# A fused attention and transformer block: TensorE's order, one exponential a tile, and the place of a halo copy

## The edit

`PE_PLAN` has the scores of tiles 0 and 1 of group n + 2 six places later, behind the products of tile 1, where they stood ahead of masked tile 1. The masked scores of a tile are announced once for all 1024 columns instead of once for each half, TensorE waits once for the previous tile's exponential, and ScalarE takes one exponential of 128x1024 where it took two of 128x512; the counts of the semaphores follow. In the stream, ScalarE's `halo` for the next tile stands behind the exponentials and the turned probabilities of the current tile, where it stood ahead of them.

```diff
@@ -342,7 +342,7 @@
 
 
         SCORES, MASKED, WITH_V, SUMS = range(4)
-        PE_PLAN = ((MASKED, 0), (SUMS, 1), (SCORES, 0), (SCORES, 1), (MASKED, 1), (WITH_V, 0), (MASKED, 2), (WITH_V, 1), (MASKED, 3),
+        PE_PLAN = ((MASKED, 0), (SUMS, 1), (MASKED, 1), (WITH_V, 0), (MASKED, 2), (WITH_V, 1), (SCORES, 0), (SCORES, 1), (MASKED, 3),
                    (WITH_V, 2), (MASKED, 4), (WITH_V, 3), (SCORES, 2), (SUMS, 0), (SCORES, 3), (MASKED, 5), (WITH_V, 4),
                    (SCORES, 4), (MASKED, 6), (WITH_V, 5), (SCORES, 5), (SCORES, 6), (MASKED, 7), (WITH_V, 6),
                    (SCORES, 7), (WITH_V, 7))
@@ -363,15 +363,14 @@
         def masked_t(pe, n, j):
             i = QT * n + j
             pe.wait_ge(s_mk, i + 1)
-            for h in range(2):
-                if i >= 1:
-                    pe.wait_ge(s_ex, 2 * i + h - 1)
-                for c in range(4 * h, 4 * h + 4):
-                    out = ps[:, 4 * BANK + P * c:4 * BANK + P * (c + 1)]
-                    nc.tensor.matmul(out, ks[:, n % SLOTS, P * c:P * (c + 1)], qs[:, n % SLOTS, P * j:P * (j + 1)],
-                                     start=True, stop=False)
-                    mm = nc.tensor.matmul(out, drop[:, j, P * c:P * (c + 1)], M["minus_i"][:], start=False, stop=True)
-                mm.then_inc(s_st, 1)
+            if i >= 1:
+                pe.wait_ge(s_ex, i)
+            for c in range(KBLK):
+                out = ps[:, 4 * BANK + P * c:4 * BANK + P * (c + 1)]
+                nc.tensor.matmul(out, ks[:, n % SLOTS, P * c:P * (c + 1)], qs[:, n % SLOTS, P * j:P * (j + 1)],
+                                 start=True, stop=False)
+                mm = nc.tensor.matmul(out, drop[:, j, P * c:P * (c + 1)], M["minus_i"][:], start=False, stop=True)
+            mm.then_inc(s_st, 1)
 
         def pv(pe, n, j):
             i = QT * n + j
@@ -379,7 +378,7 @@
                 pe.wait_ge(s_vh, n + 1)
             if j % 4 == 0 and n >= 1:
                 pe.wait_ge(s_cx[j // 4], 2 * n)
-            pe.wait_ge(s_ex, 2 * i + 2)
+            pe.wait_ge(s_ex, i + 1)
             o = BANK * (6 + j // 4) + P * (j % 4)
             for c in range(KBLK):
                 lane = LANE * (c % 4)
@@ -433,10 +432,8 @@
             i = QT * n + j
             if i >= 2:
                 act.wait_ge(s_pv, i - 1)
-            for h in range(2):
-                act.wait_ge(s_st, 2 * i + h + 1)
-                nc.scalar.activation(ET[:, j % 2, 4 * h:4 * h + 4, :], ps[:, BANK * (4 + h):BANK * (5 + h)], ACT.Exp,
-                                     scale=EXP_SCALE).then_inc(s_ex, 1)
+            act.wait_ge(s_st, i + 1)
+            nc.scalar.activation(ET[:, j % 2, :, :], ps[:, BANK * 4:BANK * 6], ACT.Exp, scale=EXP_SCALE).then_inc(s_ex, 1)
 
         def products_out(act, n, half):
             act.wait_ge(s_pv, QT * n + 4 * half + 4)
@@ -550,7 +547,7 @@
         def dropped(dve, n, j):
             g = n % 2
             if n >= 1:
-                dve.wait_ge(s_st, 2 * (QT * (n - 1) + j) + 2)
+                dve.wait_ge(s_st, QT * (n - 1) + j + 1)
             V.tensor_scalar(drop[:, j, :], S[:, g, j, :], cut[:, g, j:j + 1].bitcast(F32), mx[:, n, j:j + 1],
                             ALU.is_lt, ALU.add).then_inc(s_mk, 1)
 
@@ -667,7 +664,7 @@
                     if n % HEADS == 0:
                         sp.wait_ge(M["parts"], 4 * (b + 1))
                     if n >= SLOTS:
-                        sp.wait_ge(s_st, 2 * QT * (n - SLOTS + 1))
+                        sp.wait_ge(s_st, QT * (n - SLOTS + 1))
                     head, tokens, ready = slice(HD * h, HD * (h + 1)), slice(T * b, T * (b + 1)), s_qk[n % SLOTS]
                     for i in range(SPLIT):
                         for k in range(SPLIT):
@@ -1550,8 +1547,6 @@
                     for d in range(PAIR):
                         if exists(u, d + 2):
                             squares(u, d + 2, 1)
-                        if exists(u, d + 1):
-                            halo(u, d + 1)
                         if exists(u, d + 3):
                             stage(u, d + 3)
                         if d == 0 and behind(u, 3) is not None:
@@ -1561,6 +1556,8 @@
                         if exists(u, d):
                             exps(u, d)
                             turned_out(PT_, u, d, lambda c: pt[:, c, :])
+                        if exists(u, d + 1):
+                            halo(u, d + 1)
                         if exists(u, d + 3):
                             squares(u, d + 3, 0)
                         if exists(u, d + 1):
```

## The computation

```python
k_top = max(1, int(TOP_K_RATIO * T))                    # 716
scores = jnp.einsum('bhqd,bhkd->bhqk', q, k) * D ** (-0.5)
topk_vals, topk_idx = jax.lax.top_k(scores, k_top)
sparse = jnp.full_like(scores, NEG_FILL)                # -10000
sparse = sparse.at[bi, hi, ti, topk_idx].set(topk_vals)
attn = jax.nn.softmax(sparse, axis=-1)
ctx = jnp.einsum('bhqk,bhkd->bhqd', attn, v)
...
for i in range(DEPTH):                                  # 6 layers
    x = attn_layer(shift_tokens(x), Wqkv[i], q_scale[i], k_scale[i], Wo[i]) + x
    x = ffn_layer(shift_tokens(x), ln_g[i], ln_b[i], W1[i], b1[i], W2[i], b2[i]) + x
...
x = x + attn_branch(xn) + ffn_branch(xn)
```

## Where the time went without the edit

| what | value |
|---|---|
| time, median of 3 (lowest to highest) | 3671.88 us (3668.37 to 3675.6) |
| the profiled execution: time, span | 3675.4 us, 3673.6 us |
| busy over the span | PE 75%, DVE 79%, ACT 81%, POOL 22% |
| 150 to 1700 us (top-k): busy | PE 942.01, DVE 1375.34, ACT 1388.94 us; granted PE clock 0.61 |
| 1750 to 3600 us (stream): busy | PE 1679.12, DVE 1381.78, ACT 1445.84 us; granted PE clock 1.00 |

### Profiler output for the unedited kernel

How to read it: one execution, slowest core, us unless ns; L and a number is a source line. 1 busy time by engine, 2 the same in 40 slices (tenths; PEclk the granted TensorE clock), 3 DMA queues, 4 the chain that set the end, 5 groups by cost and what they waited for, 6 DMA issues and landing times. The chain is left out here.

```text
span 3673.6 us, 109646 instructions
## 1 busy us (share of the span) xinstructions
PE 2771.0 (75%) x41202; PEld 1911.0 (52%) x41203; DVE 2912.4 (79%) x5796; ACT 2978.6 (81%) x5825; POOL 810.5 (22%) x576
## 2 busy tenths in 40 slices
PE   5356666665656656666899999999999999999986
PEld 3144444444444444453666666666666666666654
DVE  5899888889998998876777777777777777777773
ACT  4899999999999999955777777777777777777773
POOL 0000000000000000004434344343434434344340
PEclk7566556666666666568999999999999999999997
DMA  0000000000000000002222222222222222222220
GB/s 23 6 7 7 8 7 7 6 6 8 7 8 8 8 8 7 5 12 81 55 53 74 52 65 62 64 59 51 74 52 65 63 63 60 50 74 52 64 52 31
DMA packets 93508, 134.37 MB, mean 37 GB/s; under 512 B 32512, under 2 KB 34688, under 8 KB 92928
## 3 DMA queue, kind: packets, MB, share of 16 engines
q1 hardware_dynamic: 93312, 131.89, 14.6%
HBM read 20.62 MB, written 1.05 MB: 6 GB/s over the span
## 5 line engine op out<-in xcount | busy, mean ns | idle before, releaser
L423 ACT ACTIVATE junk_act<-scores,points 128x1024 bf16<-128x1024 f32 x512 | 581.0, 1138 | 21.1 <-DVE points L500 21.1
L358 PE MATMUL ps<-k_stack,q_stack 72*128 72x512 bf16 x512 | 229.2, 566 | 420.6 <-DMA k_stack<-k_parts 226.4
L371 PE MATMUL ps<-q_stack,k_stack 72*128 72x128 bf16 x2048 | 406.1, 286 | 177.9 <-ACT exps_t_a L438 174.1
L1506 ACT ACTIVATE exps_b<-ps,less_max,rnorm_q_scaled 128x64 f32<-128x64 f32 x1536 | 465.5, 443 | 6.2 <-DVE less_max L1666 4.7
L1185 POOL TENSOR_TENSOR k_cos<-k_normed,rotary_scaled 128x1024 f32<-128x1024 f32 x96 | 226.5, 2359 | 919.2 <-PE ps L1267 676.3
L373 PE MATMUL ps<-minus_ident,drops 128*128 128x128 bf16 x2048 | 409.4, 288 | 0.0
L371 PEld LDWEIGHTS ps<-q_stack,k_stack 72*128 72x128 bf16 x2048 | 273.5, 135 | 254.3 <-issue 238.9
L1248 PE MATMUL ps<-w_qkv,x_tile 128*128 128x512 f32 x768 | 383.8, 603 | 24.1 <-DMA w_o<-b_wo 16.3
L438 ACT ACTIVATE exps_t_a<-ps 128x512 f32<-128x512 f32 x512 | 282.0, 589 | 94.8 <-PE ps L373 94.8
L657 POOL COPY v_head<-v_a 128x64 f32<-128x64 f32 x32 | 7.6, 238 | 1552.4 <-PE ps L386 1525.4
L470 DVE TENSOR_SCALAR_CACHE_REDUCE scores<-ps 128x1024 f32<-128x1024 f32 x256 | 309.0, 1217 | 36.0 <-PE ps L358 35.7
(11 more groups left out here) (208 smaller groups left out, 6639.7 us busy)
## 6 DMA issues: line engine op xcount, KB each, us to landing
v_windows<-v_tok SPq DMA_DIRECT2D x1536, 64.0 KB
w_qkv<-b_wqkv SPq DMA_DIRECT2D x18, 512.0 KB, 3.6
q_stack<-q_parts SPq DMA_DIRECT2D x288, 16.0 KB
k_stack<-k_parts SPq DMA_DIRECT2D x288, 16.0 KB
w_o<-b_wo SPq DMA_DIRECT2D x6, 512.0 KB, 3.6
w<-b_w SPq DMA_DIRECT2D x6, 341.0 KB, 3.1
w<-b_w SPq DMA_DIRECT2D x6, 192.0 KB, 2.8
x<-x_t SPq DMA_DIRECT2D x1, 1024.0 KB, 5.0
```

Of the source, the lines that this page charges most:

```text
L358: mm = nc.tensor.matmul(ps[:, BANK * (2 * (j % 2) + h):BANK * (2 * (j % 2) + h + 1)], qs[:, n % SLOTS, P * j:P * (j + 1)], ks[:, n % SLOTS ...
L371: nc.tensor.matmul(out, ks[:, n % SLOTS, P * c:P * (c + 1)], qs[:, n % SLOTS, P * j:P * (j + 1)], start=True, stop=False)
L423: nc.scalar.activation(junk_a[:, j % 2, :], S[:, g, j, :], ACT.Sign, bias=at, accum_out=cnt[:, g, k, j:j + 1]).then_inc(s_ct, 1)
L1506: ins = nc.scalar.activation(pe_[:, h, :], ps[:, at:at + 2 * WIN], ACT.Exp, bias=less[:, h:h + 1], scale=rq[:, d % 2, h:h + 1])
```

## Forecast, written ahead of the run

It took the top-k stage to end with whichever of ScalarE and VectorE waits, and TensorE as the stream's busiest engine: 3671.9 - 45 (top-k stage) - 12 (halo), about 3615 us, between 3568 and 3662, with chance 0.82 of faster.

## On the chip

The kernel now needs 1.5% less time.

| | before | after |
|---|---|---|
| time, median (lowest to highest) | 3670.12 us (3666.74 to 3675.6) | 3617.24 us (3616.13 to 3622.55) |
| the profiled execution: time, span | 3675.4, 3673.6 us | 3622.55, 3620.7 us |
| ratio of the times, 95% interval | | 0.9854 [0.9837, 0.9872] |

The change takes 52.9 us, or 1.5%. The trace splits it where the stream begins. Two rows, of the kernel before and of the kernel after, from the view of one tile: TensorE's products with `v_windows`, with their first and last start at the end of the figures.

A forecast was written before the change was run, and what follows sets the result against it.

The forecast's parts named there:

- TensorE, standing before the scores until their stacks had landed, held back masked tile 1 behind it: Top-k stage: in-order TensorE stands 207.9 us before group n + 2's scores, making tile 1's exponential 3.08 us late in one period.
- some 70 us of ScalarE's wait belonged to tile 1: Top-k stage: of ScalarE's 94.1 us wait for masked products, some 70 us belong to tile 1, nearly all to go.
- ScalarE's waits turn into time one for one: Top-k stage: it ends with whichever of ScalarE and VectorE waits; removed waits less the exponential's cost gain about 45 us.
- The forecast that this could take up the whole gain: Top-k stage, opposing case: VectorE sets the period, removed waits reappear as its waits, 3700 us; chance of slower 0.10.
- the single exponential gives back about 22 us: Top-k stage: waiting for all sixteen matmuls costs about 0.7 us in each of 32 periods, mostly at tile 5, 22 us.
- halo's move brings the turned context 0.4 us earlier in every second tile: Stream: TensorE gets the turned context about 0.4 us earlier in every second tile, exponentials unmoved; 12 us counted.
- a bound of 19: Stream: the most that halo's move could gain in 48 pairs of tiles, 19 us, of which 12 were counted.
- the 45 of the stage: Top-k stage: its whole predicted gain, about 45 us, with the single exponential's cost already taken off.

## Review

### Why the prediction was right, and which of its terms were mis-sized

The prediction was 3615 us, 57 us under the kernel before; the change takes 3617.24 us, 52.9 us under it. The direction and the two places of the gain were right; that the size came out so near is in part luck, as three terms were mis-sized and their errors nearly cancel. The main cause is TensorE's order in the top-k stage: with that order alone the kernel took 3627.78 us instead of 3671.81, 44.0 us less. Halo's place alone took off 19.9 us, and the single exponential alone added 13.1 us. The three sum to -50.8 us.

- **That TensorE, standing before the scores until their stacks had landed, held back masked tile 1 behind it: right.** In the kernel before, TensorE stood 207.9 us there, and ScalarE waited 58.5 us ahead of tile 1's exponentials over 31 groups. With the new order alone the second figure is 2.1 us. With the old order and a third of the transfers, so that the stacks land early, it is 2.1 us too, and the period, from one group's first exponential to the next group's, is 46.34 us against 46.33 with the new order and 47.91 before. (That kernel as a whole took 4188.67 us, because one tile of its altered scores went through the exact repair behind the stage.) Either cure gives the same, so the standstill itself was the cause.
- **That some 70 us of ScalarE's wait belonged to tile 1: too much.** It was 58.5 us; 21.1 us more belonged to tile 5, which the order doesn't touch and which kept them. The wait for the first half of tile 1 swung between 0.3 and 3.9 us in 28 of the groups, so the one period that was looked at, with 3.08 us, said little on the sum.
- **That ScalarE's waits turn into time one for one: a term was left out.** With the order alone ScalarE waited 56.0 us less for masked products but 13.3 us more for VectorE's threshold points (28.4 us for 15.1). Once ScalarE comes in time it meets VectorE. The forecast that this could take up the whole gain did not come true: VectorE's own wait for ScalarE's counts, ahead of the second and third points, fell from 51.3 to 9.4 us over 200 to 1540 us with the order alone, so it had room to follow.
- **That the single exponential gives back about 22 us: twice the measured size, and the place half wrong.** With two halves in place of the single exponential, and all else as in the change, the kernel is 10.1 us faster (3606.46 us for 3616.51). At tile 5 the wait did rise, from 21.1 to 43.9 us. But there the halves had a cost too: split by a wait, they hold ScalarE 1.29 us, the single one 0.92 us. With the wait ahead of it tile 5 takes 1.80 us with halves and 2.34 with the single exponential, 0.54 us more, and the other seven tiles give back 0.44 us, as the next instruction follows 0.91 us after the start instead of 0.96 at most of them. In a steady period the difference is about 0.13 us, some 4 us in all. About 6 us come in the last two groups, which the prediction never looked at: at full clock a tile takes 2.36 us there instead of 1.61, since filling the two banks and emptying them no longer overlap. A part of the 6 us that was not separated is the lower granted clock of TensorE there, 0.71 of full speed for 0.78.
- **That halo's move brings the turned context 0.4 us earlier in every second tile and moves nothing else: right, its sum too low.** TensorE's wait at the variance fell from 1.03 to 0.61 us, a pair of tiles from 40.1 to 39.7 us, and the exponentials didn't move but got a wait of 0.32 us for `less_max` ahead of them. I counted 12 us by discounting a bound of 19; the trace of the change gives 18.9 us for the stream, and with halo alone moved the kernel took 3651.92 us, 19.9 us less (7 to 23 by its interval). Nothing behind halo took any of it, as ScalarE waited there for TensorE anyway (0.95 us before, 0.56 after).

So the sum came out 4 us off because three errors nearly cancel, which is luck: the order was taken at some 67 us (the 45 of the stage and the 22 given back) and gave 44.0, the single exponential was charged 22 and cost 10.1, and halo was taken at 12 and gave 19.9.

How little the merging of two exponentials into one saves can be read from the rows. ScalarE's exponential of 128x1024, read from PSUM, took 1.016 us in the mean and one of 128x512 0.589 us, and two halves in a row held the engine 0.96 us against 0.91 for one, 0.05 us apart. The Trainium skill, "ScalarE: Activation LUTs", section "What ACT_TABLE_LOAD costs", states 186 ns plus 0.833 ns for each element of a row, and an overlap of about 93 ns between instructions in a row: 1039 and 613 ns here, and an estimate of 93 ns saved by the merge at each tile. The durations agree within 4%. The saving is half the page's, and the measurement decides.

### What to carry to other kernels

In this kernel TensorE passed a late DMA on to everything that stood behind it in its order, and ScalarE paid with 58.5 us: before reordering, find in the waits what the engine stands before, and if that work is not needed soon, put it behind the work that others wait for. Merging two instructions into one saves little when they already overlap (0.05 us here), and it turns a pair of half buffers that fill and empty in turn into one that does either: look at the stretches where nothing else lies between two uses, the drain of the pipeline above all. Of the variants measured, the best was the new order with halo moved and the exponential left in halves, 3606.46 us.

### What was not expected of the hardware

Issuing was the slow part of the transfers: eighteen DMAs of 16 KB each were issued, most of them 0.67 us apart, over 12.6 us, and the first matmul that needed them started 1.4 us after the last was issued. From 826 to 838 us the 16 DMA engines were busy for 0.13 of the time. The Trainium skill, "DMA: Bandwidth & Descriptors", section "Issuing engines are not separate DMA queues", says that issuing from several engines saves only the sequencer's time, "which is usually small relative to the DMA itself". In this trace one transfer's 0.62 us of issuing is not small beside those 1.4 us, and for the eighteen the issuing took 12.6 of the 14.0 us from the first issue to the first matmul, so here the measurement decides. Issuing from a second engine was not tried.
